# Attention units in column halves, contexts packed to 768 rows, and fc2_U loaded behind the transposes

### What does this kernel compute?

```python
# B=8, S=2048, D=1024, H=16, dh=64, rank r=48, r_out=768, r_mlp=512, I=4096
x = _layernorm(hidden_states, ln1_g, ln1_b)
Q = jnp.einsum('bsd,dhr,hre->bhse', x, q_U, q_V) + q_b[None, :, None, :]
Pk = jnp.einsum('bsd,dhr->bhsr', x, k_U)
Pv = jnp.einsum('bsd,dhr->bhsr', x, v_U)
K = jnp.einsum('bhsr,hrd->bhsd', Pk, k_V) + k_b[None, :, None, :]
V = jnp.einsum('bhsr,hrd->bhsd', Pv, v_V) + v_b[None, :, None, :]
scores = jnp.einsum('bhse,bhte->bhst', Q, K) * scale      # causal
attn = jax.nn.softmax(scores, axis=-1)
ctx = jnp.einsum('bhst,bhtd->bhsd', attn, V)
attn_out = ctx @ out_U @ out_V + out_b
h = hidden_states + attn_out
x2 = _layernorm(h, ln2_g, ln2_b)
hmid = jax.nn.gelu(x2 @ fc1_U @ fc1_V + fc1_b, approximate=True)
return h + hmid @ fc2_U @ fc2_V + fc2_b
```

### What was edited?

The matmuls of the units Q, K, V, W and "bo" are each split into two of 64 output columns of the array, issued one after the other into the two halves of the bank's partitions. The normalised context goes to a staging tile cs, from which the SP queue copies its groups of 24 rows into a CN of 6 x 512 columns, densely packed; AoT, Wo and the loops of W and OP shrink from 8 to 6 chunks, and the rate of the W slots goes from 2.1 to 1.6. The bias updates of S for tiles 8 to 15 (`dve_hs`) go from one after each OP tile to four behind tile 7 and four behind tile 11. The loads of fc2_U for a block wait for the transposes of that block.

```diff
--- before.py
+++ after.py
@@ -239,7 +239,9 @@
 
     Qr = [at("Qr%d" % i, T, BF16, 24 + 8 * i) for i in range(2)]
     Kr = [at("Kr%d" % i, T, BF16, 28 + 8 * i) for i in range(2)]
-    CN = [at("CN%d" % b, NP * TB, BF16, (40, 48, 56, 160)[b]) for b in range(NB)]
+    CN = [at("CN%d" % b, 6 * TB, BF16, (40, 48, 56, 160)[b]) for b in range(NB)]
+    cs = [at("cs%d" % b, TB, BF16, (46, 54, 62, 166)[b]) for b in range(NB)]
     vU = at("vU", 2 * CH * 384, BF16, 72)
     Wq = [at("Wq%d" % i, 1024, BF16, 84 + 2 * i) for i in range(2)]
     VA = [at("VA%d" % i, NT * 512, BF16, 88 + 16 * i) for i in range(2)]
@@ -250,9 +252,9 @@
     AT = [at("AT%d" % i, 1024, BF16, 152 + 2 * i) for i in range(4)]
     ctt = [at("ctt%d" % i, TB, F32, 168 + 2 * i) for i in range(2)]
     rb = [at("rb%d" % i, TB, F32, 172 + 2 * i) for i in range(2)]
-    Wo = at("Wo", NP * D, BF16, 0)
+    Wo = at("Wo", 6 * D, BF16, 0)
     oU = at("oU", CH * 768, BF16, 88)
-    AoT = at("AoT", 6 * 1024, BF16, 72)
+    AoT = at("AoT", 6 * 768, BF16, 72)
     oB = at("oB", 6 * 128, BF16, 192)
     oVp = [at("oV%d" % i, D, BF16, (100, 102, 144, 146, 148, 150)[i]) for i in range(6)]
 
@@ -327,6 +329,7 @@
     d_qu = [sem("d_qu%d" % i) for i in range(2)]
     d_ku = [sem("d_ku%d" % i) for i in range(2)]
     d_oU, d_oV = sem("d_oU"), sem("d_oV")
+    d_pk = [sem("d_pk%d" % b) for b in range(NB)]
     d_s = [sem("d_s%d" % t) for t in range(NT)]
     d_acc = [sem("d_acc%d" % b) for b in range(NB)]
     d_f1U, d_f2V = sem("d_f1U"), sem("d_f2V")
@@ -830,8 +834,8 @@
     merge = [("A", jc, h) for jc in range(6) for h in range(2)] + [("ob",), ("bo", 0), ("bo", 1), ("fb",)]
     jobs += [(STEPS * 5 + 4, STEPS * 7 - 1, u) for i, u in enumerate(merge)]
     fill(jobs, 11, STEPS * 7 - 1, lambda g: 1.5 if g < 88 else 1.35)
-    fill([(STEPS * 7, STEPS * 7 + 13, ("W", hc, h)) for hc in range(NP) for h in range(2)],
-         STEPS * 7, STEPS * 7 + 13, lambda g: 2.1)
+    fill([(STEPS * 7, STEPS * 7 + 13, ("W", hc, h)) for hc in range(6) for h in range(2)],
+         STEPS * 7, STEPS * 7 + 13, lambda g: 1.6)
     order, unit_no = [], {}
     for u in early + prelude + [u for s in slots for u, i, n in s if i == 0]:
         unit_no[u] = len(order)
@@ -897,17 +901,19 @@
                     pe.wait_ge(u_ev, done("Wq", p, 1))
                 w = Wq[p % 2]
             for c in range(i0, i1):
-                m = pe.matmul(bank[:, :], w[:, 128 * c:128 * (c + 1)],
-                              x1T[j][:, TB * c:TB * (c + 1)], start=c == 0, stop=c == CH - 1)
+                for o in (0, 64):
+                    m = pe.matmul(bank[o:o + 64, :], w[:, 128 * c + o:128 * c + o + 64],
+                                  x1T[j][:, TB * c:TB * (c + 1)], start=c == 0, stop=c == CH - 1)
         elif kind == "V":
             g_, t = u[1], u[2]
             if g_ == 0 and t == 0 and i0 == 0:
                 pe.wait_ge(d_vU, 16)
             w0 = CH * 384 * g_
             for c in range(i0, i1):
-                m = pe.matmul(bank[:, 0:384],
-                              x1T[t // 4][:, TB * c + 128 * (t % 4):TB * c + 128 * (t % 4 + 1)],
-                              vU[:, w0 + 384 * c:w0 + 384 * (c + 1)], start=c == 0, stop=c == CH - 1)
+                for o in (0, 64):
+                    x0 = TB * c + 128 * (t % 4) + o
+                    m = pe.matmul(bank[o:o + 64, 0:384], x1T[t // 4][:, x0:x0 + 64],
+                                  vU[:, w0 + 384 * c:w0 + 384 * (c + 1)], start=c == 0, stop=c == CH - 1)
         elif kind == "A":
             jc = u[1]
             if jc == 0 and u[2] == 0:
@@ -940,13 +946,16 @@
                 pe.wait_ge(d_oV, 96)
                 pe.wait_ge(u_ev, done("ob"))
             for jc in range(6):
-                m = pe.matmul(bank[:, :], oB[:, 128 * jc:128 * (jc + 1)],
-                              oVp[jc][:, TB * u[1]:TB * (u[1] + 1)], start=jc == 0, stop=jc == 5)
+                for o in (0, 64):
+                    m = pe.matmul(bank[o:o + 64, :], oB[:, 128 * jc + o:128 * jc + o + 64],
+                                  oVp[jc][:, TB * u[1]:TB * (u[1] + 1)], start=jc == 0, stop=jc == 5)
         else:
             p, h = u[1], u[2]
             for jc in range(i0, i1):
-                m = pe.matmul(bank[:, :], AoT[:, 1024 * jc + 128 * p:1024 * jc + 128 * (p + 1)],
-                              oVp[jc][:, TB * h:TB * (h + 1)], start=jc == 0, stop=jc == 5)
+                for o in (0, 64):
+                    a0 = 768 * jc + 128 * p + o
+                    m = pe.matmul(bank[o:o + 64, :], AoT[:, a0:a0 + 64],
+                                  oVp[jc][:, TB * h:TB * (h + 1)], start=jc == 0, stop=jc == 5)
         if i1 == n:
             m.then_inc(u_pe, 1)
 
@@ -982,8 +991,9 @@
             m = dve.tensor_copy(dst[:, :, 0:HQ],
                                 bank[:, 0:384].rearrange("p (h e) -> p h e", e=HQ))
         elif kind == "A":
-            m = dve.tensor_copy(AoT[:, 1024 * u[1] + TB * u[2]:1024 * u[1] + TB * (u[2] + 1)],
-                                bank[:, :])
+            dst = AoT[:, 768 * u[1] + 384 * u[2]:768 * u[1] + 384 * (u[2] + 1)]
+            m = dve.tensor_copy(dst.rearrange("p (g e) -> p g e", e=HQ),
+                                bank[:, :].rearrange("p (g e) -> p g e", e=32)[:, :, 0:HQ])
         elif kind == "ob":
             m = dve.tensor_copy(oB[:, :].rearrange("p (j e) -> p j e", e=128),
                                 bank[:, 0:6].unsqueeze(2).to_broadcast([128, 6, 128]))
@@ -1082,10 +1092,40 @@
         p, j = k // 4, k % 4
         if k == 0:
             dve.wait_ge(d_sp[3], 16)
-        dve.tensor_tensor(CN[j][:, TB * p:TB * (p + 1)], CT[k % 2][:, :], rb[k % 2][:, :],
+        if p:
+            dve.wait_ge(d_pk[j], 16 * packs(p))
+        dve.tensor_tensor(cs[j][:, :], CT[k % 2][:, :], rb[k % 2][:, :],
                           ALU.mult)._wait_ge(c_rb, k + 1).then_inc(c_n, 1)
 
     last_step = [step_of(k // 4, k % 4, 2 * (k % 4) + 1) for k in range(32)]
+    def pieces(p):
+        out = []
+        for q in range(4):
+            r0 = 96 * p + HQ * q
+            n = min(HQ, 128 - r0 % 128)
+            out.append((q, 0, r0, n))
+            if n < HQ:
+                out.append((q, n, r0 + n, HQ - n))
+        return out
+    def packs(p):
+        return sum(len(pieces(i)) for i in range(p))
+    def sp_pack(sp, k):
+        p, j = k // 4, k % 4
+        sp.wait_ge(c_n, k + 1)
+        for q, i, r, n in pieces(p):
+            sp.dma_start(CN[j][r % 128:r % 128 + n, TB * (r // 128):TB * (r // 128 + 1)],
+                         cs[j][32 * q + i:32 * q + i + n, :]).then_inc(d_pk[j], 16)
+    def sp_phase1(sp):
+        for k in range(32):
+            sp_pack(sp, k)
 
     INV, NORM = 1, 2
 
@@ -1304,15 +1344,15 @@
             t = u[1]
             b = t // 4
             if t % 4 == 0:
-                pe.wait_ge(c_n, 29 + b)
+                pe.wait_ge(d_pk[b], 16 * packs(NP))
             if t == 0:
                 pe.wait_ge(u_ev, NU)
-            for p in range(NP):
+            for i in range(6):
                 for h in range(2):
                     m = pe.matmul(bank[:, TB * h:TB * (h + 1)],
-                                  CN[b][:, TB * p + 128 * (t % 4):TB * p + 128 * (t % 4 + 1)],
-                                  Wo[:, D * p + TB * h:D * p + TB * (h + 1)],
-                                  start=p == 0, stop=p == NP - 1)
+                                  CN[b][:, TB * i + 128 * (t % 4):TB * i + 128 * (t % 4 + 1)],
+                                  Wo[:, D * i + TB * h:D * i + TB * (h + 1)],
+                                  start=i == 0, stop=i == 5)
             m.then_inc(o_pe, 1)
         elif kind == "F":
             b = u[1]
@@ -1492,10 +1532,12 @@
             dve_op(dve, t)
             if t and t not in (8, 12):
                 dve_op_rs(dve, t - 1)
-            if t >= 2 and t + 6 < NT:
-                dve_hs(dve, t + 6)
             if t in (7, 11, 15):
                 dve_op_rs(dve, t)
+            if t in (7, 11):
+                for i in range(1, 5):
+                    dve_hs(dve, t + i)
         for b in range(NB):
             if b:
                 for t in range(4):
@@ -1558,8 +1600,10 @@
 
     def pool_f2u(pool, q):
         pool.wait_ge(o_pe, 4 * q + 4)
+        for i in range(4):
+            pool.wait_ge(d_tu[i], 16 * (q + 1))
         for i in range(8):
-
             pool.dma_start(f2U[q][:, 512 * i:512 * (i + 1)],
                            dram["fc2U"][:, 4096 * q + 512 * i:4096 * q + 512 * (i + 1)]).then_inc(
                                d_f2U[q], 16)
@@ -1689,6 +1733,7 @@
         @block.sync
         def _(sp):
             sp_phase0(sp)
+            sp_phase1(sp)
             sp_phase2(sp)
             sp_phase3(sp)
 
```

### What did one profiled run look like?

How to read it: one execution, slowest core, us unless ns; L and a number is a source line. 1 busy time by engine, 2 the same in 40 slices (tenths; PEclk the granted TensorE clock), 3 DMA queues, 4 the chain that set the end, 5 groups by cost and what they waited for, 6 DMA issues and landing times.

```text
span 1105.9 us, 15186 instructions; the slowest of 8 cores (1096.6 to 1105.9 us)
## 1 busy us (share of the span) xinstructions
PE 1045.6 (95%) x5514; PEld 438.7 (40%) x5514; DVE 549.0 (50%) x1011; ACT 537.2 (49%) x646; POOL 196.9 (18%) x189
## 2 busy tenths in 40 slices
PE   3989999999999999989998999999999999999995
PEld 1434444443333333333333444444444444444442
DVE  6468988654554545565557870012030433743611
ACT  2335255357777778866764435333323354333220
POOL 2021431300000002100021217750000000113113
PEclk9999999999999999998998999999999999999998
DMA  8973387712111018530167979940210016032211
GB/s 164 207 204 86 68 160 155 172 21 58 20 20 20 2 20 121 80 48 1 58 138 195 144 85 177 205 86 18 54 24 1 1 39 115 20 95 90 55 46 77
DMA packets 89734, 92.62 MB, mean 84 GB/s; under 512 B 66112, under 2 KB 70336, under 8 KB 88384
## 3 DMA queue, kind: packets, MB, share of 16 engines
q0 software_dynamic: 20112, 52.74, 26.3%
q1 hardware_dynamic: 69552, 38.92, 15.1%
HBM read 91.94 MB, written 16.78 MB: 98 GB/s over the span
## 4 chain that ended last, share of the span: by engine, by line
PE 73%; DVE 12%; DMA 5%; issue 4%; ACT 3%; SPq 1%; POOL 1%; POOLq 0%; DVEq 0%; ACTq 0%
PE ub L900 11%; PE db L1374 10%; PE db L1340 9%; PE sd L1030 6%; PE ct L1065 6%; PE db L378 6%; PE db L1312 5%; PE db L352 5%; PE db L366 4%; DMA wv<-wvT 4%; PE ub L908 3%; DVE st L417 3%; PE db L1353 3%; PE db L1327 2%; PE ub L948 2%
## 5 line engine op out<-in xcount | busy, mean ns | idle before, releaser
L1040 ACT ACTIVATE AT<-sd 128x1024 bf16<-128x1024 f32 (+1 forms) x320 | 267.7, 897 | 99.1 <-PE sd L1030 98.7
L1423 ACT ACTIVATE HM<-db,csts 128x512 bf16<-128x512 f32 x128 | 80.8, 684 | 138.9 <-PE db L1340 138.8
L1374 PE MATMUL db<-HM,f2U 128*128 128x512 bf16 x512 | 120.3, 379 | 1.6 <-ACT HM L1423 1.6
L1340 PE MATMUL db<-P,f1V 128*128 128x512 bf16 x512 | 120.3, 379 | 0.1
L1030 PE MATMUL sd<-Qr,Kr 64*128 64x512 bf16 (+3 forms) x640 | 93.4, 352 | 8.5 <-ACT AT L1040 8.0
L1065 PE MATMUL ct<-AT,VA 128*64 128x512 bf16 (+3 forms) x640 | 90.1, 361 | 3.3 <-DVE AT L1047 3.3
L1374 PEld LDWEIGHTS db<-HM,f2U 128*128 128x128 bf16 x512 | 49.9, 98 | 62.5 <-issue 3.3
L1340 PEld LDWEIGHTS db<-P,f1V 128*128 128x128 bf16 x512 | 50.0, 98 | 60.8 <-issue 0.8
L1515 DVE CAST P<-db 128x1024 bf16<-128x1024 f32 x4 | 4.9, 1225 | 138.3 <-PE db L1374 138.3
L900 PE MATMUL ub<-x1T,Wq 128*128 128x512 bf16 x256 | 68.6, 387 | 1.9 <-DVE tta L406 1.6
L900 PE MATMUL ub<-x1T,kU 128*128 128x512 bf16 x256 | 66.3, 381 | 0.2 <-DVE Wq L961 0.2
(11 more groups left out here) (155 smaller groups left out, 1331.4 us busy)
## 6 DMA issues: line engine op xcount, KB each, us to landing
S<-xs POOLq DMA_DIRECT2D x32, 512.0 KB, 11.7
xs<-X SPq DMA_DIRECT2D x4, 2048.0 KB, 9.3
x_out<-S SPq DMA_DIRECT2D x16, 512.0 KB, 2.7
wr<-wrT POOLq DMA_DIRECT2D x4, 1024.0 KB, 18.1
X<-x_in SPq DMA_DIRECT2D x2, 2048.0 KB, 13.9
f1V<-fc1V POOLq DMA_DIRECT2D x16, 256.0 KB, 4.7
f2U<-fc2U POOLq DMA_DIRECT2D x32, 128.0 KB, 5.7
X<-x_in SPq DMA_DIRECT2D x4, 512.0 KB, 7.9
```

The costliest lines, as they stand in the source:

```text
L1040: act.activation(c3(AT[q % 4])[:, :, off:TB], c3(SD[q % 2])[:, :, off:TB], AF.Exp, scale=0.125)._wait_ge(a_qk, q + 1).then_inc(a_exp, 1)
L1340: m = pe.matmul(bank[:, TB * e:TB * (e + 1)], f1V[ic // 8][:, 1024 * pc + 128 * (ic % 8):1024 * pc + 128 * (ic % 8 + 1)], P1[b][:, TB * pc ...
L1374: m = pe.matmul(DB[2 + p2 // 2][:, TB * (p2 % 2):TB * (p2 % 2 + 1)], f2U[ic // 8][:, 512 * (ic % 8) + 128 * p2:512 * (ic % 8) + 128 * (p2 ...
L1423: m = act.activation(HM[i % 4][:, TB * e:TB * (e + 1)], DB[job_db[("H", b, i)]][:, TB * e:TB * (e + 1)], AF.Gelu_apprx_tanh, bias=scol("fc ...
```

### What were the times without the change?

| what | value |
|---|---|
| time, median of 3 runs | 1105.22 us (1103.16 to 1220.65) |
| time of the profiled execution, and its span on the slowest core | 1107.47 us, 1105.9 us |
| spans of the 8 cores | 1096.6 to 1105.9 us |
| TensorE (PE) busy | 1045.6 us, 95% of the span |
| VectorE (DVE), ScalarE (ACT), GpSimd (POOL) busy | 549.0, 537.2, 196.9 us |
| granted TensorE clock, cores 0 to 7 | 0.989 to 0.996 of full |
| chain that ended last | PE 73%, DVE 12%, DMA 5% |

### What happened to the run time?

New time over old: 0.9767, so faster.

The changed kernel took 1079.97 us (median) against 1105.87 us for the kernel before on the same chip. The ratio of the undisturbed runs is 0.9767, with a 95% interval of 0.9745 to 0.9789: faster by 2.3%, or 25.9 us. The forecast was 1077 us. In both sets one run in four was disturbed and is left out of the ratio.

The account below looks back on a forecast made before the run. TensorE was taken to bound attention, nearly without a gap, and the projection. Gains of 15 + 5 + 10 = 30 us gave 1105 - 30 = 1075 us; ScalarE binding in some steps made it 1077, range 1060 to 1100.

Parts of the forecast that it names:

- two halves cost no more than a whole one: Attention units: two column halves run side by side, so units in halves should take as long as before.
- The danger named for the other side: Attention: 0.06 us lost per pair of halves, some 900 unit matmuls losing 54 us, about 1144 us; slower by over 2%: 0.15.
- the change of tile shape that costs: Attention steps on TensorE: each change of tile shape seems to cost about 0.10 us; halves save one of three.
- 15 us for the halves: Attention: one shape change of 0.10 us saved in each of 150 counted steps, 15 us.
- 2 us for ScalarE: Attention: ScalarE binding in some steps moves the forecast from 1075 to 1077 us.
- 5 us for the W matmuls: Merged-weight units: packing to 768 rows takes away 24 matmuls at 0.216 us each, 5 us.
- 10 us for the projection: Output projection, bound by TensorE: 64 fewer matmuls save 14 us, 4 given back as waits, 10 us taken.
- the first transposes come no earlier: Projection stretch: with VectorE close to binding, the first transposes come no earlier; part of why 4 us go back as waits.
- the later pieces of fc2_U lie off the path: Projection stretch: the later fc2_U pieces, like the small pack transfers, lie off the path; no time was counted for them.

### Why was the prediction right, and where it was wrong?

**The main cause.** The time fell by 25.9 us, from 1105.87 to 1079.97. Three things on TensorE's path make up 24.4 us of it; TensorE is busy 94 to 95% of the span. They are 8.5 us from the units in halves (the other matmuls of attention, each issued as two of 64 columns, which spares a change of tile shape ahead of the contexts), 5.4 us from fewer matmuls for the merged weight in the attention stretch (first score matmul to first projection matmul, median of the 8 cores: 372.4 us before, 358.5 after), and 10.5 us from 64 fewer matmuls in the projection stretch (from there to the first H matmul of the MLP: 77.1 before, 66.6 after). With the units whole again, and all else of the change in place, the kernel took 1087.84 us and the attention stretch 367.0 instead of 358.5 us. With the halves put alone into the kernel before, it took 1096.22 us and the stretch fell by 8.3 us. So the halves bring the same with the rest and without it.

**Right: two halves cost no more than a whole one.** The prediction read this from the context matmuls, four of which take 0.56 us where two whole ones take 0.43. After the change, twelve halves of the units take 1.32 us, six whole ones at 0.216 us would take 1.30. The danger named for the other side, 0.06 us lost for each pair and 1144 us in all, did not come true.

**Right: it is the change of tile shape that costs.** The prediction held that going from 128-column to 64-column tiles costs about 0.10 us, wherever it happens. With only the last matmul of each step in halves, the order of shapes has as many changes as with whole units, and the kernel took 1090.12 us, no better than the 1087.84 us of whole units; the attention stretch was 368.3 against 367.0 us. Beyond the columns streamed, a unit and its contexts took 0.246 us in both, and 0.143 us with halves throughout. The Trainium skill says on the page "TensorEngine Tiling (Array Packing)", in the section "Key Properties", that changing the tiling mode, as against the tile, drains TensorE. The trace agrees in the price: 0.12 us beyond the streamed columns between unit and contexts with whole units, 0.04 us in halves. Whether the engine drains in that time it does not show.

**Wrong in size: 15 us for the halves.** The step was 0.10 us times 150 steps, less 2 us for ScalarE. What the halves saved in changes of shape came near it: on core 0, against the kernel with whole units, 10.2 us ahead of the contexts and 3.0 us behind them, 13.2 us together. But 3.5 us of it were given back to ScalarE: in 38 steps the scores take 0.07 to 0.10 us longer, since the faster TensorE comes to them earlier and its second tile of scores follows only when an exponential has ended. And 1.7 us went to the clock, for which the prediction had no term: after, core 0 ran 6.8 us of attention at the lower granted clock (0.51), and with whole units it did not. That leaves 8.0 us on this core and 8.5 us in the median; on two cores that had the lower clock for as long in both kernels it was 9.9 and 10.0 us. With its own 5 us for the W matmuls (measured 5.4) the sum of the attention stretch was 20, or 18 with ScalarE's 2 us taken off, where 13.9 were measured.

**Right in size, not in reasons: 10 us for the projection.** The prediction took 64 matmuls, 14 us, and gave 4 back for waits, on the grounds that the first transposes come no earlier; measured were 10.5 us net. The transposes did come earlier: on the slowest cores the last one of the first block is issued 26.1 us behind the first projection matmul before and 20.6 us after, in part because VectorE's updates were moved out of its way. So the waits are only 1.3 us for that transpose, since VectorE needs 3.0 us for a tile and TensorE 2.6, and 1.0 us for ScalarE ahead of the MLP. The rest is clock again: seven cores of eight ran the first 3.4 us of the projection at the lower granted clock, which costs 1.8 us, where before four cores did.

**Wrong: that the later pieces of fc2_U lie off the path.** This was the largest mistake, and hidden by the result: the change itself made the loads wait. With the pieces begun as before and everything else of the change in place, the kernel took 1093.85 us, 14 us more, and the projection stretch 75.5 instead of 66.6 us in the median of the cores and 82.0 us on the slowest. The transposes of the first block then took 12.7 us to land instead of 3.1 there, and TensorE waited 7.2 to 15.2 us for them. So the packing of the projection would have brought 77.1 - 75.5 = 1.6 us there in place of 10.5. The kernel before had the same collision (5.4 us to land) but 30.4 us of projection matmuls to hide it under. The shorter projection leaves 22.6 us, and it also brings the loads of the second block ahead of the end of the first block's transposes; without the new wait most of the gain would have turned into a DMA wait. The prediction also left out the new order of VectorE's updates, which is worth 2.3 us: with the old order the kernel took 1082.13 us and the wait for the first transposes was 3.7 instead of 1.3 us.

**What balanced.** 20 us were expected from attention and 13.9 came; 10 from the projection and 10.5 came; 2 us were kept back. So 28 us were forecast and 25.9 came, and the 1.5 us between 24.4 (13.9 + 10.5) and 25.9 were not traced; the stretches are medians and the time is that of the slowest core. That the projection's 10 us came out is in part luck, since they rested on two new orders that the prediction gave no value. The range of 1060 to 1100 us was wide enough to take in this as well as the kernel without the new wait, at 1093.85 us.

**Open.** Whether the new wait would do anything in the kernel before was not tried; there TensorE stood at most 0.8 us for the first transposes. How much of the 14 us comes from the first block's pieces and how much from the second's was not tried apart. How far TensorE runs ahead on a free half of its columns was seen only in one kind of step, as about four matmuls.

### What carries over to other kernels?

Where TensorE goes round between tile shapes, count the changes of shape per round, and price one from the gap between starts against a stretch of one shape; matmuls of full width can take the neighbour's shape for nothing if their two halves are issued by turns. Before shortening a stretch, look at which transfers it holds apart or hides: a load beside a transpose is harmless only while there is other work to wait under, and once that work is gone its order has to be set by a wait. And compare waits over whole stretches of both kernels: a view that ends at the same time in both cuts off the end of the slower one's stretch.

### What did the runs show of the hardware that was not expected?

- TensorE runs ahead on a free column half. With all lower halves issued before all upper ones, the upper ones started beside the fifth lower one, 0.68 us after the first, and a run of eight took 2.00 us instead of 1.33 by turns; the whole kernel took 1104.16 us, where 1220 were expected. Context matmuls of the lower side even started (402.76 us) ahead of unit matmuls of the upper side (402.91 us) that stand before them in the program. The Trainium skill, on the page "TensorE: Matmul & The Clock Gate" in the section "The mechanism", says that matmuls start and end strictly in program order; this trace does not bear that out across column halves, and the measurement decides.
- The pieces of fc2_U, 1 MB of bfloat16 for a block, lengthened the transposes of a 128x1024 tile beside them from 3.1 to 12.7 us to landing (medians of four and three, slowest core; 8.7 to 13.8 us beside the pieces on the other cores). A transpose issued together with the first two of them, in the kernel before, took 5.4 us.
- Weight loads cost nothing extra in halves: 12 of them, twice as many as before for the same work, went beside 12 matmuls in 1.32 us.
